# Adjacency loads issued by GpSimd with a cast to fp32r in flight, into one ring of four slots

**Profiler page.** The page is one execution under the profiler, slowest core; times in us unless marked ns, Lnnn a source line. Parts: engine busy times, 40 slices in busy tenths (PEclk is TensorE's granted clock), DMA queues, the critical chain, the costliest instruction groups (busy, mean ns, idle before and its releaser), DMA issues.

```text
span 1003.6 us, 15016 instructions
## 1 busy us (share of the span) xinstructions
PE 994.5 (99%) x4422; PEld 826.4 (82%) x4422; DVE 740.5 (74%) x945; ACT 664.4 (66%) x659; POOL 0.3 (0%) x6
## 2 busy tenths in 40 slices
PE   9999999999999999999999999999999999999997
PEld 7888888888888888888888888888888888888885
DVE  2469862997749966697759977499666977599775
ACT  3356555876677766776667766776667766666556
POOL 0000000000000000000000000000000000000000
PEclk9999999999999999999999999999999999999999
DMA  5769886699839988499866998499884998679981
GB/s 157 248 241 407 307 292 211 259 407 314 304 138 395 388 301 307 155 405 355 306 230 263 407 313 304 137 397 388 299 307 157 406 352 305 229 260 398 331 292 47
DMA packets 96938, 294.00 MB, mean 293 GB/s; under 512 B 6560, under 2 KB 31392, under 8 KB 96928
## 3 DMA queue, kind: packets, MB, share of 16 engines
q1 hardware_dynamic: 96656, 293.63, 80.5%
q10 hardware_dynamic: 272, 0.26, 0.1%
HBM read 285.47 MB, written 8.39 MB: 293 GB/s over the span
## 4 chain that ended last, share of the span: by engine, by line
PE 98%; ACT 1%; DMA 0%; DVE 0%; issue 0%
PE acc L256 92%; PE acc L218 6%; PE acc L241 1%; DMA x_res<-u_t 0%; PE acc L284 0%; ACT adj_raw L319 0%; ACT std L322 0%; ACT rows L312 0%; ACT rows L342 0%; DVE rows L435 0%; DVE rstd L431 0%; DVE neg_mean L426 0%
## 5 line engine op out<-in xcount | busy, mean ns | idle before, releaser
L256 PE MATMUL acc<-y_parts,adj_f 128*128 (+1 forms) x4048 | 920.1, 389 | 0.0
L256 PEld LDWEIGHTS acc<-y_parts,adj_f 128*128 128x128 f32 x4048 | 759.4, 188 | 157.5
L308 ACT ACTIVATE adj_f<-adj_raw 128x2048 fp32r<-128x2048 int32 x256 | 489.6, 1918 | 260.7 <-PE acc L256 231.1
L414 DVE TENSOR_TENSOR deg_part<-deg_part,adj_raw 128x1024 fp32r<-128x1024 f32 x512 | 626.8, 1224 | 33.3 <-DMA adj_raw<-adj 13.6
L431 DVE RECIPROCAL rstd<-std 128x1 f32<-128x1 f32 x64 | 10.3, 161 | 104.5 <-ACT std L322 104.3
L441 DVE TENSOR_TENSOR rows<-acc,rows 128x256 f32<-128x256 f32 x64 | 27.1, 424 | 79.7 <-ACT rows L342 79.2
L218 PE MATMUL acc<-x_res,rows 128*128 128x256 f32 x256 | 55.5, 379 | 0.7 <-DMA x_res<-u_t 0.7
L218 PEld LDWEIGHTS acc<-x_res,rows 128*128 128x128 f32 x256 | 48.6, 190 | 8.0 <-DMA x_res<-u_t 1.4
L400 DVE TENSOR_TENSOR y_parts<-acc,y_parts 128x512 f32 x32 | 21.9, 691 | 38.9 <-ACT y_parts L300 38.9
L342 ACT ACTIVATE rows<-acc 128x256 f32<-128x256 f32 x64 | 24.0, 375 | 21.3 <-PE acc L256 15.1
L300 ACT ACTIVATE y_parts<-acc 128x512 f32 (+1 forms) x32 | 18.8, 596 | 25.8 <-PE acc L218 25.8
(11 more groups left out here) (19 smaller groups left out, 54.5 us busy)
## 6 DMA issues: line engine op xcount, KB each, us to landing
adj_raw<-adj SPq DMA_DIRECT2D x256, 1024.0 KB, 5.1
rows<-x_t SPq DMA_DIRECT2D x32, 256.0 KB, 2.8
out<-rows SPq DMA_DIRECT2D x64, 128.0 KB, 4.1
x_res<-x SPq DMA_DIRECT2D x56, 128.0 KB, 4.0
adj_raw<-x SPq DMA_DIRECT2D x1, 1024.0 KB, 6.3
x_res<-u_t ACTq DMA_DIRECT2D x1, 256.0 KB, 4.3
```

The lines of the kernel that those rows point to most:

```text
L256: done = nc.tensor.matmul(acc[b][:, :], adj_f[r][:, j, b * P:(b + 1) * P], rhs[j], start=(first and j == 0), stop=False, skip_group_check= ...
L308: nc.scalar.activation(adj_f[r][:, :, :], adj_raw[r][:, :, :], ACT.Copy).then_inc(adj_converted, 1)
L414: nc.vector.tensor_tensor(deg_part[:, :], deg_part[:, :].bitcast(fp32), adj_raw[r][:, j], ALU.add).then_inc(adj_counted, 1)
```

**Old kernel.**

| what | value |
|---|---|
| median time of 3 runs | 1007.62 us (1007.52 to 1008.17) |
| span of the profiled execution | 1003.6 us |
| TensorE matmul busy | 994.5 us, 99% |
| VectorE busy | 740.5 us, 74% |
| ScalarE busy | 664.4 us, 66% |
| GpSimd busy | 0.3 us |
| DMA traffic | 294.00 MB, mean 293 GB/s |

**Task.**

```python
a = adj.astype(float32)
deg = sum(a, axis=0)
agg = einsum('ji,jd->id', a, x) / deg[:, None]
y = relu(einsum('id,kd->ik', agg, U))
out = layernorm(x + y)          # over the last axis, eps 1e-5
```

**Patch.** The adjacency loads move from SyncE to GpSimd and have an fp32r destination while the source in memory stays int32, so the transfer converts. They land in `adj_f`, the tiles that the matmuls read. `adj_raw` and ScalarE's conversions are gone. A load now waits until TensorE has used the slot (`banks_summed`) and VectorE has counted it (`adj_counted`). TensorE waits for the load itself, and VectorE counts from `adj_f`. `x_last`, which lay in `adj_raw[0]`, gets a tile of its own and is loaded before the last group's tiles are finished. SyncE keeps the loads of `x_t` and `x`, and the stores. The first hunks (blank lines, the `int32` name) are left out.

```diff
@@ -70,7 +46,6 @@
         y_parts = sbuf("y_parts", [P, N // P, 2 * D], fp32r)
-        adj_raw = [sbuf(f"adj_raw{r}", [P, PAIR, WIDTH], int32) for r in range(RING)]
         adj_f = [sbuf(f"adj_f{r}", [P, PAIR, WIDTH], fp32r) for r in range(RING)]
@@ -87,8 +62,7 @@
         idle = adj_f[RING - 1][:, 0, 0:2 * D]
-        x_last = adj_raw[0][:, :, :].bitcast(fp32).rearrange(
-            "p j (t d) -> p (j t) d", d=D)
+        x_last = sbuf("x_last", [P, BANKS, D], fp32)
         acc = [ctx.enter_context(nc.psum_tensor(f"acc{b}", [P, 2 * D], fp32)) for b in range(BANKS)]
@@ -122,6 +95,25 @@
+            def load_adj(g, s, r, wait_free=True):
+                n = g * SLOTS + s
+                if wait_free:
+                    pool.wait_ge(banks_summed, BANKS * n + BANKS * (1 - RING))
+                    pool.wait_ge(adj_counted, PAIR * n + PAIR * (1 - RING))
+                pool.dma_start(adj_f[r][:, :, :], adj_slots[g, s]).then_inc(adj_loaded[r], 16)
+            for r in range(RING):
+                pool.wait_ge(x_t_loaded[r], 16 * (BATCHES // RING - 1))
+                load_adj(0, r, r, False)
+            with pool.Fori(1, STEPS) as i:
+                for r in range(RING):
+                    load_adj(0, i * RING + r, r)
+            with pool.Fori(1, GROUPS) as g:
+                with pool.Fori(0, STEPS) as i:
+                    for r in range(RING):
+                        load_adj(g, i * RING + r, r)
         @block.sync
@@ -131,21 +123,6 @@
-            with sp.Fori(1, BATCHES // RING - RING) as q:
-                for r in range(RING):
-                    load_x_t(q, r)
-            for k in range(RING):
-                for r in range(RING):
-                    load_x_t(BATCHES // RING - RING + k, r)
-                sp.dma_start(adj_raw[k][:, :, :], adj_slots[0, k]).then_inc(adj_loaded[k], 16)
-            def load_adj(g, s, r):
-                n = g * SLOTS + s
-                sp.wait_ge(adj_converted, n + (1 - RING))
-                sp.wait_ge(adj_counted, PAIR * n + PAIR * (1 - RING))
-                sp.dma_start(adj_raw[r][:, :, :], adj_slots[g, s]).then_inc(adj_loaded[r], 16)
             def load_x_res(tile, k):
@@ -154,46 +131,29 @@
+            with sp.Fori(1, BATCHES // RING) as q:
+                for r in range(RING):
+                    load_x_t(q, r)
             sp.wait_ge(y_summed, BATCHES)
...
                 load_x_res(k, k)
-            with sp.Fori(0, STEPS - 1) as i:
-                for r in range(RING):
-                    load_adj(0, i * RING + (RING + r), r)
-            for r in range(RING):
-                load_adj(1, r, r)
-            def group_loads(g, last):
-                first_tile = (g - 1) * BANKS
-                def finish_tile(b, k, load=True):
-                    store(first_tile + b, b, k)
+            def finish_tiles(g, i, load=True):
+                for k in range(2):
+                    tile = (g - 1) * BANKS + i * 2 + k
+                    store(tile, bass.ds(i * 2 + k, 1), k)
                     if load:
-                        load_x_res(first_tile + b + 2, k)
-                with sp.Fori(0, STEPS // 2 - 1) as i:
-                    for k in range(2):
-                        for r in range(RING):
-                            load_adj(g, i * (2 * RING) + (k * RING + RING + r), r)
-                        finish_tile(i * 2 + k, k)
-                for r in range(RING):
-                    load_adj(g, (STEPS - 1) * RING + r, r)
-                finish_tile(STEPS - 2, 0, not last)
-                if not last:
-                    for r in range(RING):
-                        load_adj(g + 1, r, r)
-                else:
-                    n = GROUPS * SLOTS - RING
-                    sp.wait_ge(adj_converted, n + 1)
-                    sp.wait_ge(adj_counted, PAIR * n + PAIR)
-                    sp.dma_start(x_last, x_last_tiles).then_inc(x_last_loaded, 16)
-                finish_tile(STEPS - 1, 1, not last)
+                        load_x_res(tile + 2, k)
             with sp.Fori(1, GROUPS - 1) as g:
-                group_loads(g, False)
-            group_loads(LAST, True)
+                with sp.Fori(0, BANKS // 2) as i:
+                    finish_tiles(g, i)
+            sp.dma_start(x_last[:, :, :], x_last_tiles).then_inc(x_last_loaded, 16)
+            with sp.Fori(0, BANKS // 2 - 1) as i:
+                finish_tiles(LAST, i)
+            finish_tiles(LAST, BANKS // 2 - 1, False)
@@ -242,10 +202,10 @@
-            def sum_slot(g, s, r, first=False, last=False):
-                pe.wait_ge(adj_converted, g * SLOTS + s + 1)
-                rhs = [moving(s, j) for j in range(PAIR)]
+            def sum_slot(g, q, r, first=False, last=False):
+                pe.wait_ge(adj_loaded[r], g * (16 * STEPS) + q * 16 + 16)
+                rhs = [moving(q * RING + r, j) for j in range(PAIR)]
@@ -262,24 +222,24 @@
                 for r in range(RING):
-                    sum_slot(g, r, r, first=(r == 0))
+                    sum_slot(g, 0, r, first=(r == 0))
                 with pe.Fori(1, steps) as i:
                     for r in range(RING):
-                        sum_slot(g, i * RING + r, r)
+                        sum_slot(g, i, r)
...
                 for r in range(RING):
-                    sum_slot(g, (STEPS - 1) * RING + r, r, last=(r == RING - 1))
+                    sum_slot(g, STEPS - 1, r, last=(r == RING - 1))
             sum_steps(LAST, STEPS - 1)
             for r in range(RING - SWEEP):
-                sum_slot(LAST, (STEPS - 1) * RING + r, r)
+                sum_slot(LAST, STEPS - 1, r)
...
                     if b == 0:
-                        pe.wait_ge(adj_converted, LAST * SLOTS + s + 1)
+                        pe.wait_ge(adj_loaded[r], 16 * GROUPS * STEPS)
                     for j in range(PAIR):
@@ -299,13 +259,6 @@
                                      ACT.Copy).then_inc(y_high_done, 1)
-            def convert(n, q, r, wait_used=True):
-                act.wait_ge(adj_loaded[r], 16 * q + 16)
-                if wait_used:
-                    act.wait_ge(banks_summed, BANKS * n + BANKS * (1 - RING))
-                nc.scalar.activation(adj_f[r][:, :, :], adj_raw[r][:, :, :], ACT.Copy).then_inc(adj_converted, 1)
@@ -322,16 +275,6 @@
-            def convert_step(g, i, k=None):
-                q = g * STEPS + i
-                convert(q * RING + 2, q, 2)
-                convert(q * RING + 3, q, 3)
-                if k is not None:
-                    find_std((g - 1) * BANKS + i, bass.ds(i, 1), k)
-                convert(q * RING + 4, q + 1, 0)
-                convert(q * RING + 5, q + 1, 1)
             def copy_high_half(g, before, b):
@@ -355,31 +298,15 @@
                 write_high(BATCHES // BANKS - 1, k)
-                if k == 2:
-                    convert(0, 0, 0, False)
-                if k == 5:
-                    convert(1, 0, 1, False)
-            convert(2, 0, 2, False)
-            convert(3, 0, 3, False)
-            convert(4, 1, 0)
-            convert(5, 1, 1)
-            with act.Fori(1, STEPS) as i:
-                convert_step(0, i)
             fill_rows(0, False)
...
                     for k in range(2):
-                        convert_step(g, i * 2 + k, k)
+                        find_std((g - 1) * BANKS + i * 2 + k, bass.ds(i * 2 + k, 1), k)
                 fill_rows(g)
-            with act.Fori(0, STEPS // 2 - 1) as i:
+            with act.Fori(0, STEPS // 2) as i:
                 for k in range(2):
-                    convert_step(LAST, i * 2 + k, k)
-            convert_step(LAST, STEPS - 2, 0)
-            q = GROUPS * STEPS - 1
-            convert(q * RING + 2, q, 2)
-            convert(q * RING + 3, q, 3)
-            find_std(LAST * BANKS - 1, slice(BANKS - 1, BANKS), 1)
+                    find_std((LAST - 1) * BANKS + i * 2 + k, bass.ds(i * 2 + k, 1), k)
             for b in range(BANKS + 2):
@@ -403,16 +330,16 @@
-            def count_slot(n, q, r, g=None, first=False):
+            def count_slot(n, q, r, g=None):
...
                 for j in range(PAIR):
-                    if not first or r or j:
+                    if g is None or j:
                         dve.wait_ge(adj_counted, n * PAIR + j)
-                    nc.vector.tensor_tensor(deg_part[:, :], deg_part[:, :].bitcast(fp32), adj_raw[r][:, j],
-                                            ALU.add).then_inc(adj_counted, 1)
+                    nc.vector.tensor_tensor(deg_part[:, :], deg_part[:, :].bitcast(fp32),
+                                            adj_f[r][:, j].bitcast(fp32), ALU.add).then_inc(adj_counted, 1)
@@ -452,10 +379,10 @@
             for r in range(RING):
-                count_slot(r, 0, r, 0 if r == 0 else None, first=True)
+                count_slot(r, 0, r, 0 if r == 0 else None)
             with dve.Fori(1, STEPS) as i:
                 for r in range(RING):
-                    count_slot(i * RING + r, i, r, 0 if r == 0 else None)
```

(7 more changed lines are left out.)

**Forecast.** The prediction took TensorE's adjacency matmuls to bound the kernel, unchanged in count, shapes and order, with start and tail unchanged. The sum was 1007.6 + 0, forecast as 1007.5 us, range 1004 to 1150.

**Outcome.** Run time went up by 1.6%.

The kernel became slower: 1024.56 us, median of three runs (1022.64 to 1026.34), against 1007.62 us, a ratio of 1.0165 with a 95% interval of 1.0149 to 1.0181.

A forecast was written before the change was run, and what follows sets the result against it.

The forecast's parts named there:

- TensorE bounds the kernel; the conversions give nothing back.: Whole kernel: adjacency matmuls hold 92% of the chain of waits; removing 489.6 us of ScalarE conversions saves nothing.
- open point: Casting loads: 288 GB/s needed against 410 for plain loads; the cast may cost up to about a quarter before TensorE starves.
- the forecast 3 us: Slot reload: of some 10.9 us, a 5.1 us landing and 2 to 3 us for GpSimd leave about 3 us.
- The strongest way to slower: Adjacency loads: cast or GpSimd's descriptors hold below 288 GB/s; 250 GB/s adds about 140 us; slower overall had 0.45.
- The start is still the projection.: Start of the kernel: the projection still sets its length, with no time added to the sum.
- That still leaves some 10 us for each: After a group's end: VectorE counts late, by 299.7 and 302.5; TensorE needs those slots again near 309 and 313.
- The tail is still the last tiles' norm, so the sum is 1007.6 + 0.: End of the kernel: the last tiles' norm still sets the tail, adding 0 to 1007.6 us.
- the slack of some 11 us: Ring of four turning in 14.5 us: after its own 3.6 us a slot has some 10.9 us for its reload.

**Why the prediction was wrong.**

It forecast no change, 1007.5 us, with slower at 0.45; the kernel measured 1024.56 us. The main cause, as the runs show it: the change folds two rings of four slots into one, so that work at the groups' ends and in the last sweep waits for late landings, and it moves the first four adjacency loads, which were spread over the last four rounds of the start's `x_t` loads, into one round. With the loads spread again and one wait at the groups' ends removed, the changed kernel took 1010.77 us; with GpSimd's casting loads alone, in the two-ring kernel, 1007.91 us against 1007.27.

- **"TensorE bounds the kernel; the conversions give nothing back."** Right. ScalarE lost 482.8 us of work and no time came of it.
- **The rate, the "open point": the cast may cost up to a quarter.** Right that it stays within that, and the cost was over-guessed. 2 to 3 us were added for GpSimd; the median landing grew from 5.1 to 5.4 us, and GpSimd is busy 716 ns for each issue. The slack came out larger than the forecast 3 us: around the second degree sum a group's last slot landed at 293.1 us, and TensorE took it some 4.5 us later (an estimate: its sum at 299.97 us less ten matmuls of 0.23 us). The Trainium skill, "DMA: Bandwidth & Descriptors", section "SWDGE vs HWDGE vs iDMA", says that a cast in flight can only be issued from GpSimd, whose descriptors are computed in software with a slower setup than those in hardware. The measured 0.3 us agrees in direction; the other kernels with casting loads gave 0.1 to 0.4 us, and no run shows that the descriptors are its cause.
- **The strongest way to slower: transfers under 288 GB/s, 1150 us and more.** Wrong mechanism. The first full group of 32 casting loads took 117.01 us, as before, and the kernel with two rings and all its adjacency loads cast showed no loss.
- **"The start is still the projection."** This step failed by 5 to 6 us. It looked at what the start does and not at when the first loads go out: three loads of 1 MB within 4 us delayed the last loads that the projection waits for. Spread over four rounds, the same loads gave 6.0 us back.
- **"That still leaves some 10 us for each" at a group's end.** The reload was checked, and it was in time. The other work that hangs on the last slot's landing was not: count, normalise, store, copy of the bank, next group's first matmuls. It cost 6.3 us in the five steps, and with the normalise moved ahead of the last count the kernel took 1015.31 us, 9.2 us less.
- **"The tail is still the last tiles' norm, so the sum is 1007.6 + 0."** This step failed as well. In the last group TensorE takes each bank through the last three slots together. This sweep needs three slots at once, and a ring of four has issued the last of them only 3.8 us before. TensorE was busy for 3.81 us of 6.80 there. With the first two causes removed, 3.5 us were left over the kernel before; with both kernels sweeping over two slots, 0.4 us.

The shared error is one: the slack of some 11 us was worked out for TensorE's steady turn through the slots, and taken to hold for every consumer at every stage. The three stages that ask for more than a steady turn make up the whole loss.

**What to carry to other kernels.**

When a stage of buffering goes, list every wait that hangs on a landing, not only the busiest engine's: ends of groups, stores that share an engine's order with the landing, and a closing stage that wants several slots at once. First loads are part of the change too: put them where the old queue had them among the loads that the start waits for. A marker that recurs once a group splits a small loss into rate, boundary, start and end, which a busy share of 98% against 99% can't.

**What the hardware showed that was not expected.**

The first matmuls run at either of two paces, whatever the kernel. From 5 to 10 us the kernel before made 23 projection matmuls (4.88 us busy, some 212 ns each) and the changed one 11 (4.61 us busy, some 419 ns each), about half the pace. The granted clock of the window is 1.00 for both, so it isn't shown that the clock makes the difference; the counts show the pace. Other executions show that it isn't the change's. The kernel before with only its last sweep shortened, the same program up to there, made 12 matmuls in this window, and its first degree sum stood at 177.44 us against 175.19:

```profile
5.00:10.00 5.00, 5.00 (x12) 4.01 (x13) 0.00 (x0) 1.13 (x1) 0.00 (x0) 1.00 0.22 78
```

The two-ring kernel with casting loads made 12 as well and still matched the kernel before, and in the changed kernel with the first loads spread and the normalise moved the first sum stood at 175.51 us. The pace is worth 2.2 to 2.5 us of the first sum's place.

At the end, TensorE's 3 us of waiting in the last sweep were followed by 3.4 us at a granted clock of 0.50, and the 36 matmuls behind the last sum took 9.78 us against 8.45 before. The Trainium skill, "TensorE: Matmul & The Clock Gate", Part 1, says that the clock is throttled by default and that activity releases it. The changed kernel agrees: the level fell after the idle time and rose once matmuls ran back to back. In the kernel with the first loads spread and the normalise moved the same sweep was followed by 3.5 us at 0.51, and the 36 matmuls took 10.02 us. But such waits don't always bring it. With only the first loads spread, TensorE waited about as long in the sweep (1.48 and 1.46 us of idle time, against 1.54 and 1.45), and the same stretch behind the last sum ran at full clock, its 36 matmuls in 8.45 us:

```profile
1000.42:1003.82 3.40, 3.40 (x19) 2.85 (x19) 1.98 (x8) 2.08 (x8) 0.00 (x0) 1.00 0.07 24
```

So some 1.3 of the 2.2 us behind the last sum in the changed kernel are not a fixed price of the change; what decides whether the level falls stays open.
